# A fused layernorm, selective scan and two-headed magnitude layer: prologue reordered, last four output tiles read back and stored plainly

## The diff under test

Prologue. The loads of `csts` and `nega` go from SyncE's queue to ScalarE's. ScalarE runs one logarithm ahead of the first statistics. `rstd_of(5)` stands ahead of the lead-in's delta, and the eviction of tile 4 between the two lead-in exponentials. The lead-in's ones, `xn`, sum and product are held in `vps` (PSUM) in place of SBUF, and the product delta times xn comes behind the two first broadcast products. Slab 0's delta is formed by tiles of 128 columns into `yp` (`wd_tile`) in place of two groups of 512 columns in F buffers. On GpSimd the cast of tile 4 stands ahead of `norm(5)`, and loads of `dgr` and `wd_bf` are spread between. `stats(6)` moves from before the first scan to behind it.

Tail. The rows of tiles 20 to 23 are read back from `out` into SBUF during the last units. VectorE adds the product with `Wo` (in PSUM) to them, and SyncE stores them plainly. The weights' part 6 of tile 22 runs before the wait for the last eviction; tile 23 is formed in `yp`.

```diff
-            e.dma_start(out=csts[:], in_=cst).then_inc(ld_cst, 16)
-            e.dma_start(out=p0_x[2], in_=xin[2 * P:3 * P, :]).then_inc(ld_x0[2], 16)
-            e.dma_start(out=nega[:], in_=acl).then_inc(ld_acl, 16)
-            for i in range(3, NS0):
+            for i in range(2, NS0):
                 e.dma_start(out=p0_x[i], in_=xin[i * P:(i + 1) * P, :]).then_inc(ld_x0[i], 16)
...
+            for i in range(4):
+                r = out_row(20 + i)
+                e.wait_ge(st_w[(12 + i) % 3], 16 * ((12 + i) // 3 + 1))
+                e.dma_start(out=tail_t[i], in_=out[r:r + P, :]).then_inc(ld_t[i], 16)
+            for i in range(4):
+                r = out_row(20 + i)
+                e.wait_ge(tev, i + 1)
+                e.dma_start(out=out[r:r + P, :], in_=tail_t[i]).then_inc(st_t, 16)
...
             neg_mean(4)
+            e.wait_ge(xev_a, 1)
+            e.tensor_copy(out=l_x, in_=xnw[:, 0:P]).then_inc(lead0, 1)
+            stats(5)
             e.wait_ge(wspL, 1)
-            e.wait_ge(xev_a, 1)
-            e.tensor_tensor(out=xnw[:, 0:P], in0=dt0[:, 1:P + 1], in1=xnw[:, 0:P], op=ALU.mult).then_inc(lead0, 1)
             e.wait_ge(zr_set, 3)
-            e.wait_ge(lead0, 1)
-            e.tensor_tensor_scan(out=dt0[:, 1:P + 1], data0=msk[:, 0:P], data1=dt0[:, 1:P + 1], initial=0.0,
+            e.tensor_tensor_scan(out=l_sum[:, 1:P + 1], data0=l_one, data1=dt0[:], initial=0.0,
                                  op0=ALU.mult, op1=ALU.add).then_inc(lead0, 1)
             e.wait_ge(lead0, 2)
             e.wait_ge(na_set, 1)
             lead_product(0)
             lead_product(1)
-            stats(5)
+            e.tensor_tensor(out=l_v, in0=dt0[:], in1=l_x, op=ALU.mult).then_inc(lead0, 1)
             neg_mean(5)
...
-                e.tensor_copy(out=sq_t[i // 2 % 2], in_=job_buf(("O", i))[:]).then_inc(tev, 1)
+                e.wait_ge(womm, 21 + i)
+                e.wait_ge(ld_t[i], 16)
+                e.tensor_tensor(out=tail_t[i], in0=held[:], in1=tail_t[i], op=ALU.add).then_inc(tev, 1)
...
+            rstd_of(5)
             lead_delta_0()
             evict_x(3)
             lead_exp_0(0)
+            evict_x(4)
             lead_exp_0(1)
-            evict_x(4)
-            rstd_of(5)
-            sp_exp(0, 0, 512, ("D", 0), 1)
+            sp_exp(0, 0, 512, yp[:, 0:512], 1)
...
+            def wd_tile(i):
+
+                e.wait_ge(ld_wd[0], 16)
+                e.wait_ge(xcast, i + 1)
+                c = (i - 1) * P
+                for k in range(NDT):
+                    t = e.matmul(yp[:, c:c + P], wd_bf[:, k * P:(k + 1) * P], xnbf[:, k * T + c:k * T + c + P],
+                                 start=(k == 0), stop=(k == NDT - 1))
+                return t
...
             transpose_x(3, p0_x[3])
+            wd_tile(1)
+            wd_tile(2)
             transpose_x(4, p0_x[4])
-            e.wait_ge(xcast, 5)
-            wd_mm(0, open_job(("D", 0)), 0, 0, range(8)).then_inc(spmm, 1)
+            wd_tile(3)
+            wd_tile(4).then_inc(spmm, 1)
             transpose_x(5, p0_x[5])
...
+            e.wait_ge(scan, 16 * NU)
+            wo_rows(8, 6, vps, (6,), 6, 7)
             e.wait_ge(yev, 17)
             wo_rows(8, 4, job_buf(("O", 20)), (7,), 6, 7).then_inc(womm, 1)
             wo_rows(8, 5, job_buf(("O", 21)), (7,), 6, 7).then_inc(womm, 1)
-            e.wait_ge(scan, 16 * NU)
-            wo_rows(8, 6, vps, (6, 7), 6, 7).then_inc(womm, 1)
-            wo_rows(8, 7, open_job(("O", 23)), (6, 7), 6, 7).then_inc(womm, 1)
+            wo_rows(8, 6, vps, (7,), 6, 7).then_inc(womm, 1)
+            wo_rows(8, 7, yp, (6, 7), 6, 7).then_inc(womm, 1)
...
             cast_x(2)
+            load_dg(0)
             cast_x(3)
-            for s in range(1, 4):
-                load_wd(s)
+            load_wd(1)
+            load_wd(2)
+            cast_x(4)
+            load_wd(3)
+            load_wd(4)
             norm(5)
-            cast_x(4)
...
-            wo_out(20)
-            e.wait_ge(tev, 1)
-            store_wo(21, sq_t[0], st_t)
-            e.wait_ge(wev, 22)
-            store_wo(22, ob[0], st_w[0])
-            e.wait_ge(tev, 2)
-            store_wo(23, sq_t[1], st_t)
-            e.wait_ge(st_t, 16 * 2)
-            e.wait_ge(st_w[0], 16 * 8)
+            e.wait_ge(st_t, 16 * 4)
```

More of the change, by code:

```diff
@@ L114, in jobs_from @@
     return new
-JOBS = ([("T", 0), ("T", 1), ("T", 2), ("V", 0), ("T", 3), ("T", 4), ("D", 0)] + [("T", k) for k in range(5, 9)]
-        + [("V", 1), ("D", "0b")] + [j for Q in range(16, 16 * NU) for j in jobs_from(Q)] + [("O", 23)])
+JOBS = ([("T", 0), ("T", 1), ("T", 2), ("V", 0)] + [("T", k) for k in range(3, 9)] + [("V", 1)]
+        + [j for Q in range(16, 16 * NU) for j in jobs_from(Q)])
 JOB_NO = {j: i for i, j in enumerate(JOBS)}
@@ L170, in _build @@
         win = sbuf("win", [P, NDT * NST])
-        dt0 = sbuf("dt0", [P, P + 1])
+        dt0 = sbuf("dt0", [P, P])
         nega = sbuf("nega", [P, P])
         csts = sbuf("csts", [P, 136])
-        cvals = sbuf("cvals", [P, 3])
+        cvals = sbuf("cvals", [P, 4])
         bn6 = sbuf("bn6", [P, NS0 * 12])
@@ L202, in _build @@
         F = [psum("F0"), psum("F1")]
+        l_one, l_x, l_v, l_sum = vps[:, 0:P], vps[:, P:2 * P], vps[:, 2 * P:3 * P], vps[:, 512:513 + P]
         ld_cst = semaphore("ld_cst")
@@ L220, in _build @@
         st_t = semaphore("st_t")
+        ld_t = [semaphore(f"ld_t_{i}") for i in range(4)]
         cv_set = semaphore("cv_set")
@@ L291, in _build @@
                    (wo_t[0], wo_t[1]), (wo_t[2], wo_t[3])]
+        tail_t = sq_t + xh_t
         def xn_cols(p, c0):
@@ L429, in _ @@
                         load_half(j + 3)
+            e.wait_ge(macc, 32)
+            for b in range(4):
+                e.wait_ge(st_m[b], 16 * 8)
+            for i in range(4):
[6 more added lines that the diff above has]
+                e.dma_start(out=out[r:r + P, :], in_=tail_t[i]).then_inc(st_t, 16)
         @blk.vector
@@ L461, in lead_product @@
                 e.tensor_tensor(out=aw3[:, 8 * h:8 * h + 8, :],
-                                in0=dt0[:, 0:P].unsqueeze(1).broadcast_to([P, 8, P]),
+                                in0=l_sum[:, 0:P].unsqueeze(1).broadcast_to([P, 8, P]),
                                 in1=nega[:, 8 * h:8 * h + 8].unsqueeze(2).broadcast_to([P, 8, P]),
@@ L468, in lead_v @@
                 e.tensor_tensor(out=aw3[:, 8 * h:8 * h + 8, :], in0=aw3[:, 8 * h:8 * h + 8, :],
-                                in1=xnw[:, 0:P].unsqueeze(1).broadcast_to([P, 8, P]),
+                                in1=l_v.unsqueeze(1).broadcast_to([P, 8, P]),
                                 op=ALU.mult).then_inc(lead0, 1)
             def lead_sums():
-                e.wait_ge(lead0, 4)
+                e.wait_ge(lead0, 5)
                 e.tensor_reduce(out=win[:, 0:NST], in_=aw3, op=ALU.add, axis=mybir.AxisListType.X).then_inc(wred, 1)
@@ L509, in _ @@
             e.memset(cvals[:, 2:3], -1.0).then_inc(cv_set, 1)
-            e.memset(dt0[:, 0:1], 0.0).then_inc(zr_set, 1)
             e.memset(dtw[:, :, 0:1], 0.0).then_inc(zr_set, 1)
-            e.memset(msk[:, 0:P], 1.0).then_inc(zr_set, 1)
+            e.memset(l_one, 1.0).then_inc(zr_set, 1)
+            e.memset(l_sum[:, 0:1], 0.0).then_inc(zr_set, 1)
             stats(0)
@@ L536, in _ @@
             lead_product(1)
-            stats(5)
+            e.tensor_tensor(out=l_v, in0=dt0[:], in1=l_x, op=ALU.mult).then_inc(lead0, 1)
             neg_mean(5)
+            e.wait_ge(lead0, 3)
             lead_v(0)
@@ L541, in _ @@
             lead_sums()
-            stats(6)
             vmult(0, 0, 512, 1, 0)
@@ L546, in _ @@
                 if n == 0:
+                    stats(6)
+                elif n == 1:
                     neg_mean(6)
                     stats(7)
-                elif n == 1:
+                elif n == 2:
                     neg_mean(7)
                     stats(8)
-                elif n == 2:
+                elif n == 3:
                     neg_mean(8)
@@ L570, in _ @@
                     vmult(s + 1, 0, T, vs_of(s + 1), 16 * (u + 1))
[L572 to L577, removed]
-                e.tensor_copy(out=sq_t[i // 2 % 2], in_=job_buf(("O", i))[:]).then_inc(tev, 1)
+            for i in range(4):
+                held = (F[JOB_NO[("O", 20)] % 2], F[JOB_NO[("O", 21)] % 2], vps, yp)[i]
+                e.wait_ge(womm, 21 + i)
+                e.wait_ge(ld_t[i], 16)
+                e.tensor_tensor(out=tail_t[i], in0=held[:], in1=tail_t[i], op=ALU.add).then_inc(tev, 1)
         @blk.scalar
@@ L597, in lead_delta_0 @@
                 e.wait_ge(ld_cst, 16)
-                e.wait_ge(zr_set, 1)
-                e.activation(out=dt0[:, 1:P + 1], in_=job_buf(("V", 0))[:, 0:P], func=AF.Exp,
+                e.activation(out=dt0[:], in_=job_buf(("V", 0))[:, 0:P], func=AF.Exp,
                              bias=bdc_s[:, 0:1]).then_inc(wspE, 1)
                 e.wait_ge(wspE, 1)
```

(68 more changed lines are left out.)

## What the kernel has to compute

```python
xn = _layernorm(x, axis=-1)                       # x: 1 x 16384 x 1024
delta = softplus(einsum('btd,ed->bte', xn, Wd) + bd)
a_pos = softplus(a_log) + 0.0001                  # 1024 x 16
state = exp(-delta_t * a_pos) * state + delta_t * b_param * xn_t   # step t, 16 states a channel
attn  = einsum('btd,ed->bte', state.sum(-1), Wo) + bo
real  = xn @ cos(theta + theta_noise);  imag = xn @ sin(phi + phi_noise)
out   = x + attn + sqrt(real * real + imag * imag)
```

## Baseline

| | |
|---|---|
| device time, median of 3 | 725.3 us (723.71 to 725.71) |
| the profiled execution's own time, and its span | 724.04 us, 722.5 us |
| span of the 8 cores | 715.8 to 722.5 us |
| busy: VectorE, ScalarE, TensorE, GpSimd | 639.1 us (88%), 509.4 (71%), 455.3 (63%), 343.2 (47%) |
| scans on VectorE (two groups) | 309.7 + 272.7 us |
| end of the last scan | 699.40 us |
| a plain store of 256 KB on SyncE's queue, to landing | 2.5 us (median of 32) |

### One profiled run, no edit

The page is one execution under the profiler, slowest core; times in us unless marked ns, Lnnn a source line. Parts: engine busy times, 40 slices in busy tenths (PEclk is TensorE's granted clock), DMA queues, the critical chain, the costliest instruction groups (busy, mean ns, idle before and its releaser), DMA issues.

```text
span 722.5 us, 7519 instructions; the slowest of 8 cores (715.8 to 722.5 us)
## 1 busy us (share of the span) xinstructions
PE 455.3 (63%) x1736; PEld 182.3 (25%) x1736; DVE 639.1 (88%) x367; ACT 509.4 (71%) x574; POOL 343.2 (47%) x317
## 2 busy tenths in 40 slices
PE   1256634455664767665778868595968768676670
PEld 1234110011221312133333323241423223222220
DVE  4769987988888999999999998999999999999970
ACT  2448698887769788867676967666866768685750
POOL 2735867687666577635344544322331335421121
PEclk9757666565885977668799989899998999899865
DMA  8887057642992314251205432425333221244676
GB/s 227 188 203 205 1 135 177 194 133 66 195 192 87 88 59 96 109 152 53 60 29 116 147 88 61 87 56 108 70 73 74 58 59 64 68 88 66 110 116 117
DMA packets 35435, 77.17 MB, mean 107 GB/s; under 512 B 11328, under 2 KB 11584, under 8 KB 35392
## 3 DMA queue, kind: packets, MB, share of 16 engines
q1 hardware_dynamic: 27328, 51.52, 23.7%
q0 software_dynamic: 8064, 25.17, 21.9%
HBM read 66.20 MB, written 23.07 MB: 124 GB/s over the span
## 4 chain that ended last, share of the span: by engine, by line
DVE 30%; PE 20%; issue 19%; ACT 19%; SPq 5%; DMA 3%; POOL 2%; DVEq 1%; ACTq 0%; POOLq 0%
DVE grot L500 26%; ACT abar L647 9%; PE F L854 5%; PE F L833 5%; PE yp L893 5%; SPq L394 4%; DVE vps L457 2%; PE F L878 2%; DMA xh<-xin 2%; PE F L821 1%; ACT delta L634 1%; PE F L869 1%; ACT delta L628 1%; DMA y_st<-xin 1%; ACT sq L681 1%
## 5 line engine op out<-in xcount | busy, mean ns | idle before, releaser
L647 ACT ACTIVATE abar<-delta,nega 128x1024 f32<-128x1024 f32 (+1 forms) x288 | 295.3, 1046 | 91.6 <-DVE grot L500 90.2
L500 DVE TENSOR_TENSOR_SCAN grot<-abar,gcar,vps 128x1024 bf16<-128x1024 f32 (+1 forms) x160 | 309.7, 2005 | 14.5 <-ACT abar L647 11.6
L893 PE MATMUL yp<-grot,dgr 128*128 128x512 bf16 x512 | 186.4, 443 | 208.6 <-DVE grot L500 184.4
L500 DVE TENSOR_TENSOR_SCAN grot<-abar,win,vps 128x1024 bf16<-128x1024 f32 (+1 forms) x128 | 272.7, 2195 | 24.2 <-ACT abar L647 18.4
L893 PEld LDWEIGHTS yp<-grot,dgr 128*128 128x128 bf16 x512 | 45.6, 103 | 322.0 <-issue 300.7
L833 PE MATMUL F<-xnbf,wd_bf 128*128 128x512 bf16 x256 | 82.9, 457 | 11.5 <-POOL xnbf L996 11.5
L1068 POOL TENSOR_TENSOR sq<-sq 128x512 f32<-128x512 f32 x32 | 41.7, 1305 | 81.1 <-ACT sq L676 81.1
L1049 POOL COPY gcar<-grot 128x2 bf16<-128x2 bf16 x80 | 21.4, 268 | 110.9 <-DVE grot L500 110.9
L1073 POOL TENSOR_TENSOR xh<-xh,sq 128x512 f32<-128x512 f32 x32 | 41.3, 1291 | 65.8 <-ACT sq L683 65.5
L854 PE MATMUL F<-cos_bf,xnbf 128*128 128x512 bf16 x192 | 58.6, 435 | 4.2 <-ACT delta L628 3.7
L854 PE MATMUL F<-sin_bf,xnbf 128*128 128x512 bf16 x192 | 54.0, 407 | 0.0
(11 more groups left out here) (122 smaller groups left out, 526.6 us busy)
## 6 DMA issues: line engine op xcount, KB each, us to landing
out<-obuf POOLq DMA_DIRECT2D x22, 512.0 KB, 5.9
dgr<-dgm POOLq DMA_DIRECT2D x16, 512.0 KB, 6.7
xh<-xin SPq DMA_DIRECT2D x32, 256.0 KB, 3.8
out<-xh SPq DMA_DIRECT2D x32, 256.0 KB, 2.5
obuf<-xin SPq DMA_DIRECT2D x9, 512.0 KB, 5.6
y_st<-xin SPq DMA_DIRECT2D x6, 512.0 KB, 5.8
wd_bf<-wds POOLq DMA_DIRECT2D x8, 256.0 KB, 8.0
wo_st<-xin SPq DMA_DIRECT2D x4, 512.0 KB, 13.6
```

The costliest lines, as they stand in the source:

```text
L500: e.tensor_tensor_scan(out=grot[:, g + c0:g + c1], data0=abar[:, ab + c0:ab + c1], data1=vps[:, c0:c1], initial=first, op0=ALU.mult, op1=A ...
L647: e.activation(out=abar[:, ab + c0:ab + c1], in_=delta[:, par + c0:par + c1], func=AF.Exp, scale=nega[:, dt * NST + n:dt * NST + n + 1]).t ...
L893: t = e.matmul(yp[:, a:a + 512], dgr[:, (s % 2) * 2048 + n * P:(s % 2) * 2048 + (n + 1) * P], grot[:, g + a:g + a + 512], start=(n == 0), ...
```

## Timing with the edit

Change in run time: -2.6%.

| | before | after |
|---|---|---|
| device time, median of 4 runs each | 725.5 us | 705.6 us (704.99 to 706.09) |
| ratio, 95% interval | | 0.9736 (0.9714 to 0.9757) |
| profiled execution's own time | 724.04 us | 706.09 us |
| span of the slowest core (of the 8 cores) | 722.5 us (715.8 to 722.5) | 704.6 us (696.9 to 704.6) |
| busy on VectorE | 639.1 us (88%) | 637.5 us (90%) |

The kernel became faster by 2.6%, 19 to 20 us, more than the forecast of 712.5 us (708 to 718 us). VectorE does the same work as before; what went is time in which it waited, or in which it had not yet begun or had already ended.

What follows compares the result with a forecast made beforehand. VectorE was taken to carry the kernel from its first scan, so the first scan's start and what follows the last count. 725.3 - 7.5 (prologue, net) - 5 (tail) gave about 712.8 us; forecast 712.5 us, range 708 to 718 us.

Steps and rivals of the forecast that it cites:

- first scan 8 us earlier: Prologue: with three waits taken off the path to delta, the first scan moves from 42.36 us to near 34.5 us.
- 0.5 us given back behind it: Unit 0, behind the first scan: stats(6) costs 1.5 us there, shorter gaps of waiting for statistics return about 1 us.
- 5 us gained in the tail: After the last scan: additions end near 707 us, then a plain 512 KB store lands in some 4 to 5 us.
- three costs on the path to delta: Prologue, before slab 0's delta: small product 3.17 us, tile 5's normalization 3.07 us, eight wide matmuls 3.57 us, all taken out.
- VectorE's lead-in would then end last: Prologue: two products of about 2.4 us each and a 2.3 us reduction finish after delta, moving less behind rstd_of(5).
- the normalization's removal: Prologue, GpSimd: tile 4 is cast straight after its eviction, no longer waiting for tile 5's normalization of 3.07 us.

## Afterwards

### Why the prediction was wrong

The time came out at 705.6 us, where 712.5 us (708 to 718 us) was forecast: right in direction, too small in size. The forecast was a sum of three terms: first scan 8 us earlier, 0.5 us given back behind it, 5 us gained in the tail. The first held. The step that failed most is the second, which let the stretch from the first to the last scan grow by 0.5 us where it shrank by 3.0 us; the third, the tail, was sized too small by 2.6 us. Both figures are means over the eight cores.

**The main cause of the gain.** Two things, which act apart. With the tail changed alone the kernel took 0.989 of its time (7.9 us of 721.7 us), with the prologue changed alone 0.9843 (11.3 us), and the product of the two is the whole ratio of 0.9736. In the tail it is the plain stores from SyncE's queue: with VectorE's four passes and the order of the matmuls kept, and the last four tiles again sent out by accumulating DMAs from GpSimd's queue, the time from the last scan to the end went back from 15.9 us to 23.2 us (23.5 us before), and the gain of the tail was gone. The queue changed together with the accumulation, and no run parts them. In the prologue it is the first scan, which starts at 33.9 us in place of 41.9 us; when the delta of slab 0 was held back in the changed kernel until the first scan started at 42.1 us, the time grew from some 0.974 to 0.9845 of before.

**The first scan, forecast 8 us earlier near 34.5 us: held** (8.0 us, mean 33.9 us). The prediction named three costs on the path to delta, a small product of 3.17 us, a normalization of 3.07 us and wide matmuls of 3.57 us, and said that VectorE's lead-in would then end last. It does: on the slowest core delta was ready at 31.33 us and VectorE's reduction ended at 32.46 us. On core 1, whose rows the forecast used, delta came 8.0 us earlier (33.44 in place of 41.40 us) and the lead-in's end 2.2 us earlier, since the statistics of tile 5 now stand ahead of it.

What the prediction had only half is why. It put the normalization's removal down to the new order (tile 4 cast ahead of tile 5's normalization). With that order put back alone the first scan still started at 33.8 us and the kernel was as fast (0.9714, 0.9687 to 0.974): in the kernel before, the normalization took 3.07 us while VectorE read two SBUF operands beside it, and with the lead-in's operands in PSUM it took 1.19 us beside the same product, although it stood ahead of the cast again. Laid beside the kernel before on core 1, that run shows its 7.9 us in three parts: 3.4 us because the small product no longer waits ahead of the lead-in's sum (it stands behind the two broadcast products), 1.9 us at the normalization, and 2.7 us at the matmuls, where 1.01 us of narrow ones are left behind the last cast in place of 3.57 us of wide ones, both at a granted clock of 0.50. The reverse trial, the lead-in back in SBUF with the new order kept, cost 1.1 us of the start. So neither the order nor the place carries much of the 8 us while the other is there. No run takes both away and nothing else, and all runs with the new prologue keep the small product's new position and the narrow matmuls, so what these two are worth is read from the two traces laid side by side and was not tried.

The product of before ended at 25.67 us, 0.15 us after the last of three GpSimd operations that had begun at 22.36 us and followed one another without a gap. With xn in PSUM the same product took 0.28 us while a GpSimd cast ran beside it (24.67 to 25.72 us, in the kernel with the old order put back); with both inputs in SBUF and no GpSimd computation beside it, in the kernel with the lead-in back in SBUF, it took 0.28 us too. So it is the company and the place together that made it long. The Trainium skill, in "SBUF — State Buffer", section "SBUF: two separate sides", calls the port pair that VectorE and GpSimd share an exclusive lock, held for a whole instruction, and has it contended when a VectorE operation with two SBUF inputs meets a GpSimd operation that reads SBUF. The traces agree on when the two meet; the product, however, was kept back through three GpSimd operations and not through one.

**0.5 us given back behind the first scan: wrong, 3.0 us were gained there.** The step was that `stats(6)` costs 1.5 us inside unit 0 and shorter gaps return 1 us. A unit is the 16 scans of one slab or half slab; there are 18. The stretch from the first scan to the product for the slab's second half took 26.7 us in place of 27.2 us, and 27.0 to 27.3 us in the other kernels with the new prologue; so there the statistics' 1.5 us came back to within 0.1 us, and at most 0.5 us more. The larger part was not foreseen at all: unit 13 took 40.05 us before and 38.51 us after in the mean, unit 14 40.24 and 39.76 us, unit 11 39.44 and 39.14 us, although their code is untouched. The busy times in stretches of unit 13, core 1 before and core 1 after (columns: stretch and its length, busy us and operations of PE, PEld, DVE, ACT and POOL, granted TensorE clock, DMA share, GB/s):

```profile
541.00:544.40 3.40, 0.00 (x0) 0.00 (x0) 3.40 (x2) 1.92 (x2) 0.00 (x0) 0.89 0.67 135
544.40:547.80 3.40, 3.12 (x8) 1.19 (x9) 3.40 (x3) 3.13 (x5) 0.48 (x1) 0.50 0.02 5
547.80:551.20 3.40, 3.40 (x11) 1.20 (x9) 3.40 (x2) 0.34 (x1) 0.78 (x1) 0.61 0.44 139
```

```profile
532.00:535.30 3.30, 0.00 (x0) 0.00 (x0) 3.30 (x2) 1.47 (x2) 0.00 (x0) 1.00 0.86 140
535.30:538.70 3.40, 2.66 (x7) 1.04 (x8) 3.40 (x3) 3.13 (x5) 0.03 (x1) 0.51 0.03 5
538.70:542.00 3.30, 3.30 (x17) 1.47 (x15) 3.30 (x2) 0.80 (x2) 1.24 (x1) 0.99 0.27 90
```

In both kernels TensorE stood idle for 5.64 or 5.65 us at the start of this unit, while the granted clock fell, and came back at 1.2 GHz (0.50 of full speed). Before, it stayed there through most of two of these stretches; after, it was back at 2.4 GHz after one. Behind that, the exponentials came late before, and VectorE's own waits in the unit show the price, before and then after:

```profile
DVE grot L500 <- ACT abar L647: 1.5, 2, 1.1
DVE grot L500 <- DVE vps L457: 0.2, 1, 0.2
```

```profile
DVE grot L514 <- DVE vps L471: 0.2, 1, 0.2
```

Where the gain comes from is shown in part only. It goes with the prologue: all kernels with the new one had a mean of 38.5 or 38.6 us in unit 13, also when the order around tile 5 was undone, when the lead-in went back to SBUF, and when the first scan was delayed by 8 us; with the tail changed alone the unit took 40.3 us. So it isn't the earlier start. One core of eight had the short stretch at 1.2 GHz before as well (38.7 us). What goes with the length is the moment at which the clock falls within the pause, by the clock's rows of all eight cores of the eight kernels: on the 46 cores where it fell 4.87 to 5.17 us into the pause it was low for 3.4 us, on the 15 where it fell 4.57 to 4.83 us into it, for 6.8 us. On three cores it fell 2.7 us into the pause; there it was low for 6.8 us too, but more of that lay in the pause, and the unit took only 0.5 us longer than the short ones. TensorE's pause itself was 5.6 us on all of them. Why nearly all cores of one kernel have the fall at the same moment stays open, and so does the rest of the 3.0 us.

**5 us in the tail: the mechanism was right, the size too small.** The forecast let the last addition end near 7.6 us after the last scan and a plain store of 512 KB land in 4 to 5 us, with 5 us of closing behind it. These parts add up to 16.6 to 17.6 us, 5.5 to 6.5 us less than the 23.1 us of the core that they were read from, so that 5 us was less than they give. Measured on the slowest core: 6.7 us to the end of the additions, landing in 5.2 to 5.7 us, 4.2 us from the last landing to the end, and 16.7 us in all, 6.4 us less than before. The other 1.2 us are a matter of which cores are compared: before, the slowest core's tail (23.1 us) was shorter than the mean (23.5 us), afterwards it was longer (16.7 against 15.9 us), as the stores landed in 3.1 to 5.7 us over the eight cores. They ran at some 400 GB/s, the accumulating ones at some 200 GB/s.

### What to carry to other kernels

The end of a kernel is priced by what follows its last compute instruction: where a last tile goes out by an accumulating DMA, its old contents can be read back while the engines still work, added on an engine that has become free, and stored plainly from SyncE's queue, which here took 7.6 us off 23.5 us. Where a small VectorE operation takes ten times its length, look at what GpSimd did in that stretch before reordering anything: an operand moved to PSUM and reordered neighbours both kept that wait off the path here, and taking one of the two away again cost 1.1 us at most. And average a cut of the span over all cores before giving prices to its parts, since the slowest core is another one in each execution.

### What the runs showed of the hardware that was not expected

- The last four stores of 512 KB tiles ran at about 400 GB/s when plain and from SyncE's queue, on each of the cores looked at, and at about 200 GB/s when accumulating and from GpSimd's queue; from issue to landing it was 3.1 to 5.7 us after and 6.0 to 12.1 us before, over the eight cores.
- A VectorE operation of 0.28 us was kept through three GpSimd operations in a row (3.17 us), and a GpSimd operation of 1.19 us through two of VectorE's, the first already under way (3.07 us); VectorE's had both inputs in SBUF, and GpSimd's read SBUF.
- The same TensorE pause of 5.6 us was followed by a clock that stayed at 1.2 GHz for 3.4 us in one kernel, where it had fallen 4.9 to 5.0 us into the pause, and for 6.8 us on seven cores of the other, where it had fallen 4.6 to 4.7 us into it; the longer stretch cost VectorE 1.5 us.
